# Decoder layer: x turned a batch ahead in attention; convolution's turns accumulate and its first products move

## The chip, the cores and the metric

One core of one Trainium2 chip. The metric is the device time of the whole program in microseconds (us), the median of repeated runs. Profiles are of one execution each.

## What is computed

A decoder layer on x of shape (16, 256, 512) in float32, in three stages, each behind a layer norm without weights:

```python
x = x + attention(layernorm(x), Wqkv, bqkv, Wo, bo)        # 16 heads of 32, rotary, causal softmax
x = x + longconv(ctx, ctx, layernorm(x), ssm_kernel, D)    # see below
x = x + moe(layernorm(x), gate_w, w1, b1, w2, b2)          # the 2 experts of 8 with the largest summed logits, gelu
```

The second stage sees the tensors as 32 heads of 8 channels. For each pair (i, j) of a head's channels kv = k_i * v_j is convolved causally with the head's 512 taps (by FFT in the reference, by matrix products with a band of taps here), D * kv is added, and the sum over i of the result times q_i is the output j. Here k and v are the same tensor (ctx), so only pairs i <= j are convolved.

## The kernel before

The stages follow each other on the one core: attention (`attention`, to about 770 us), convolution (`convolution`, to about 1246 us), experts (`experts`). In each, every engine has a program of its own, written out by hand, and the engines meet by semaphores alone; an engine that waits holds back all that stands behind it in its program. Products of float32 precision are made from three matmuls of high and low parts (`split_product`), so each operand is split: ScalarE copies the high part (rounded), VectorE or GpSimd subtracts it from the value to get the low part.

**Attention** handles 16 batches as a pipeline. `body(b0, b1, b2, b3)` is one round of 12 steps s = 0 to 11, and works on four batches at once: b0 (the batch ahead) is loaded and normalised, b1 is projected, b2 has its scores, exponentials and values, one unit of heads per step, and b3 is finished with the output projection. On TensorE a step holds the scores of a unit, the turn of the probabilities of the unit two steps back (`turn_probs`), every third step the turn of the inverse sums (`turn_inv`), then one item of `general`, then `values` of the unit three steps back. `general` (L622) holds, before: x of b1 turned in steps 0 and 1 (`turn_x`, L602), V of b1 projected in steps 2 and 10, Q and K in steps 3, 4, 7 and 9 (`QK_AT`), the output projection of b3 in 5 and 6. Results land in one of three PSUM banks `g_bank`. Behind each item follow: ScalarE's `xT_hi` (L394) and VectorE's `xT_lo` (L510) for turned x; for Q and K ScalarE's copy with bias (L401), VectorE's product with the sines (L519), GpSimd's product with the cosines and the sum (L317, L319), ScalarE's `r_hi` (L380), VectorE's `r_lo` (L486) and SyncE's loads into `q_stack` and `k_stack` (L238); for V ScalarE's copy (L409). `AFTER_QK` and `ROTATED` say in which steps those stand. VectorE also has the row maxima (L465), the normalise of y (L477, which `values` of the next group of heads waits for, as they share a bank), `yT_lo` (L481) and the layer norm of b0 (`norm_stats`, `norm_apply`), whose Newton steps run on GpSimd (`newton`, L282). GpSimd adds the output bias to the residual (L308).

**The convolution** handles 32 heads as a pipeline, one per step (`conv_schedule`). In step n TensorE turns ctx of head n + 2 (`front`), convolves blocks 1, 2 and 3 of head n (`conv`) and block 0 of head n + 1 (`split`), turns the sum of head n - 1 (`tail`), and turns the normalised rows for the experts of head n - 2 (`out`), whose logits come a step later (`last`). Block lb takes lb + 1 groups of matmuls and goes to one of two PSUM banks; VectorE multiplies each with q (`products`, L999) into `terms`. When the four blocks of a head are multiplied, VectorE adds halves of the first part of `terms` (the fold, L1032 and L1034, into `acc`), GpSimd adds the rest (L856, four adds) and then `acc` (L859), TensorE turns the sum and VectorE adds the residual to give `out_rows` (L1041). GpSimd also makes `kv_lo` (L863) of head n + 1, which block 0 of that head needs. The layer norm of the rows goes through VectorE (`bn_stats` L968, `bn_aggr` L972), ScalarE (`spreads`, L888), VectorE's reciprocal (`guess`) and ScalarE's Newton steps. VectorE's order in a step before: products 1; statistics of `mid_rows`; pairs of ctx (`make_pairs`, L1008); products 2 and 3; `bn_aggr`; fold; `out_rows`, its statistics; `zT_lo`; `bn_aggr`; products 0 of the next head; reciprocal. SyncE's order: `mid_rows`, `res_rows`, taps, `ctx_rows`, then the stores of `out_rows` and `zT`.

Of the kernel before, what the change touches and what calls it, by code (L numbers as in the profile page):

```python
# [19 lines left out]
F32 = mybir.dt.float32  # L20
# [8 lines left out]
P = 128  # L29
# [85 lines left out]
def attention(nc, x, Wqkv, bqkv, Wo, bo, cos_t, sin_t, ssm_kernel, ssm_D, x_mid, taps_d):  # L115
# [3 lines left out]
    with ExitStack() as ctx:  # L119
# [82 lines left out]
        QK_AT = (3, 4, 7, 9)  # L202
        AFTER_QK = (4, 5, 8, 10)
        ROTATED = (6, 7, 10)
# [61 lines left out]
        def _(pool):  # L266
# [36 lines left out]
            def body(b0, b1, b2, b3):  # L303
                for s in range(12):
                    if s == 3 and b3:
                        pool.wait_ge(res_loaded, b3.n * 16 + 16)
                        bo_both = view(bo_rows[:], 0, [[0, NT], [1, C]])
                        pool.tensor_tensor(x_res, x_res, bo_both, ALU.add).then_inc(res_biased, 1)  # L308
# [11 lines left out]
                    if s == 4 and b0:  # L320
                        newton(b0)
# [4 lines left out]
        def _(act):  # L326
# [55 lines left out]

            def body(b0, b1, b2, b3):
                for s in range(12):
# [5 lines left out]
                    if s in (1, 2) and b1:  # L390
                        t = s - 1
                        act.wait_ge(xt_done, b1.n * 2 + (t + 1))
                        ge(act, v_done, b1.n * 2)
                        act.activation(xT_hi[:, :, t * P:(t + 1) * P], bank[:].rearrange("p (k t) -> p k t", k=KT),  # L394
                                       ACT.Copy).then_inc(xt_hi_done, 1)
# [8 lines left out]
                    if s in (3, 11) and b1:  # L404
                        t = (3, 11).index(s)
                        act.wait_ge(v_done, b1.n * 2 + (t + 1))
                        if t == 0:
                            ge(act, pv_done, b1.n * 12 - 12)
                        act.activation(v_rows[b1.parity][:, t], bank[:].rearrange("p (h d) -> p h d", d=HD), ACT.Copy).then_inc(v_out, 1)  # L409
# [16 lines left out]
        def _(dve):  # L426
# [61 lines left out]

            def body(b0, b1, b2, b3):
                for s in range(12):  # L490
                    now = group_at(s, 6, b2, b3)
# [7 lines left out]
                    bank = g_bank[(s - 1) % 3]  # L499
# [7 lines left out]
                    if s in (1, 2) and b1:  # L507
                        dve.wait_ge(xt_hi_done, b1.n * 2 + s)
                        cols = slice((s - 1) * P, s * P)
                        dve.tensor_tensor(xT_lo[:, :, cols], bank[:].rearrange("p (k t) -> p k t", k=KT),  # L510
                                          xT_hi[:, :, cols].bitcast(F32), ALU.subtract).then_inc(xt_lo_done, 1)
# [23 lines left out]
        def _(pe):  # L535
# [14 lines left out]
            pe.wait_ge(w_lo_done, 10)  # L550
# [51 lines left out]
            def turn_x(b, t):  # L602
                pe.wait_ge(xn_done, b.n * 2 + (t + 1))
                for k in range(KT):
                    ins = pe.transpose(g_bank[t][:, k * P:(k + 1) * P], x_in[:, t, k * P:(k + 1) * P], ident[:])
                ins.then_inc(xt_done, 1)
# [15 lines left out]
            def general(s, b1, b3):  # L622
# [3 lines left out]
                if s == 0 and b1:  # L626
                    ge(pe, qk_out, b1.n * 4)
                    turn_x(b1, 0)
                if s == 1 and b1:
                    ge(pe, v_out, b1.n * 2)  # L630
                    turn_x(b1, 1)
                if s in (2, 10) and b1:
                    t = (2, 10).index(s)
                    if b3 and t == 0:
                        ge(pe, x_mid_done, b3.n * 2)
                    if t:
                        pe.wait_ge(qk_out, b1.n * 4 + 3)
                    pe.wait_ge(xt_lo_done, b1.n * 2 + (t + 1))
                    project_rows((xT_hi, xT_lo), (wT_hi, wT_lo), slice(t * P, (t + 1) * P), slice(2 * C, 3 * C), bank, v_done)
                if s in QK_AT and b1:  # L640
                    i = QK_AT.index(s)
                    pe.wait_ge(xt_lo_done, b1.n * 2 + 2)
                    if i == 2:
                        pe.wait_ge(qk_out, b1.n * 4 + 2)
                    if i == 3 and b3:
                        pe.wait_ge(x_mid_done, b3.n * 2 + 2)
                    project_qk(b1, i, bank)
                if s in (5, 6) and b3:
                    t = s - 5
                    if b1:  # L650
                        pe.wait_ge(qk_out, b1.n * 4 + 1) if t else pe.wait_ge(v_out, b1.n * 2 + 1)
# [6 lines left out]
            def body(b0, b1, b2, b3):  # L658
                for s in range(12):
# [9 lines left out]
                    general(s, b1, b3)  # L669
# [4 lines left out]

            schedule(pe, body)
# [73 lines left out]
def convolution(nc, x_mid, ctx_in, taps_d, gate_w, logits, x_out, zT_d):  # L749


    with ExitStack() as ctx:
# [48 lines left out]
        def _(sp):  # L801
            sp.dma_start(gate_rows[:], gate_w).then_inc(S["gate_loaded"], 16)

            def body(step):
                early, front, split, tail, out = (step.head(d) for d in (3, 2, 1, -1, -2))
                if front:
                    h = sp.snap(front.n)
                    ge(sp, S["mid_normed"], front.n - 1)
                    sp.dma_start(mid_rows[front.parity][:], mid_v[bass.ds(h * P, P), :]).then_inc(mid_loaded[front.parity], 16)
# [12 lines left out]
                if early:  # L822
# [3 lines left out]
                    sp.dma_start(ctx_rows[:], src).then_inc(S["ctx_loaded"], 16)  # L826
                if tail:
# [14 lines left out]
        def _(pool):  # L842
# [5 lines left out]
            def body(step):  # L848
                split, tail = (step.head(d) for d in (1, -1))
                if tail:  # L850
                    pool.wait_ge(S["acc_done"], tail.n + 1)
                    t = terms[tail.parity]
                    for j, (a, b) in enumerate(((5, 4), (7, 6), (5, 8), (5, 7))):
                        if j >= 2:
                            pool.wait_ge(S["half_summed"], tail.n * 5 + j)
                        pool.tensor_tensor(t[:, :, a * P:(a + 1) * P], t[:, :, a * P:(a + 1) * P],  # L856
                                           t[:, :, b * P:(b + 1) * P], ALU.add).then_inc(S["half_summed"], 1)
                    pool.wait_ge(S["half_summed"], tail.n * 5 + 4)
                    pool.tensor_tensor(t[:, :, 5 * P:6 * P], t[:, :, 5 * P:6 * P], acc[:, :, 0:P],  # L859
                                       ALU.add).then_inc(S["half_summed"], 1)  # L860
# [8 lines left out]
        def _(act):  # L869
# [18 lines left out]
            def spreads(step, front, tail):  # L888

                if front:  # L890
                    act.wait_ge(stats_chain[0], front.n * 2 + 2)
                if tail:
                    act.wait_ge(stats_chain[1], tail.n * 2 + 2)
# [602 lines left out]
```

## Time and profile before

| | us |
|---|---|
| median of 3 runs (lowest, highest) | 2663.52 (2662.64, 2666.98) |
| profiled execution | 2667.22 |
| its span | 2665.5 |
| TensorE busy in the span | 2491.2 (93%) |
| VectorE, ScalarE, GpSimd busy | 1121.0, 1136.7, 753.0 |

A view's times are in us from the span's start unless marked ns. PE is TensorE, DVE VectorE, ACT ScalarE, POOL GpSimd, SPq SyncE's queue of DMA issues. In a row of the timeline the first number is the start, the second how long the instruction (or the merged run of equal ones, xN) took, and in brackets stands how long the engine was idle before it and what ended that. L numbers are lines of the kernel.

### The profile page before, as it was taken

The page shows a single profiled execution, that of the slowest core. Times are in us where ns is not written, and L with a number is a line of the kernel's source. Part 1 is how long each engine was busy: PE and PEld are TensorE (multiplying, and loading weights), DVE is VectorE, ACT ScalarE, POOL GpSimd, SP SyncE. Part 2 cuts the span into 40 slices and gives each one's busy share as a digit, 9 for nine tenths or more (in the row PEclk, how much of TensorE's full clock was granted, in tenths as well). Part 3 has the DMA queues.
Part 4 walks back from the last instruction along what each step waited for, and adds up shares of the span by engine and source line. Part 5 has one row for each costly group of instructions (what it writes and reads, how often), then busy time and mean ns, then how long its engine had stood idle before and what let it go on. Part 6 is the DMA issues. An engine that isn't in the chain of part 4 may idle for free.

```text
span 2665.5 us, 42352 instructions
## 1 busy us (share of the span) xinstructions
PE 2491.2 (93%) x14600; PEld 2104.9 (79%) x14600; DVE 1121.0 (42%) x2009; ACT 1136.7 (43%) x2836; POOL 753.0 (28%) x707
## 2 busy tenths in 40 slices
PE   6999999999968888885999999999999999999998
PEld 5778787878757777784788888888888888888887
DVE  4555555555549888884422112211221122121221
ACT  3676667676756666663422222222222222222222
POOL 2444444444328888883000000000650000000000
PEclk8999999999979999997999999999999999999999
DMA  6575757575724454444421011110331011101100
GB/s 145 84 124 89 125 85 125 86 124 88 113 79 128 154 153 151 150 150 151 141 92 64 24 40 64 63 54 10 123 115 64 1 63 64 63 4 60 63 16 16
DMA packets 129939, 233.64 MB, mean 88 GB/s; under 512 B 12312, under 2 KB 20792, under 8 KB 129824
## 3 DMA queue, kind: packets, MB, share of 16 engines
q1 hardware_dynamic: 125104, 223.12, 34.2%
q0 software_dynamic: 2560, 8.39, 0.9%
q8 instruction: 79, 1.29, 0.2%
q10 hardware_dynamic: 2160, 0.53, 0.1%
q14 instruction: 36, 0.29, 0.0%
HBM read 131.18 MB, written 50.50 MB: 68 GB/s over the span
## 4 chain that ended last, share of the span: by engine, by line
PE 52%; DMA 0%; DVE 0%; ACT 0%; SPq 0%; issue 0%; DVEq 0%; ACTq 0%
PE moe_bank L744 17%; PE moe_bank L745 17%; PE moe_bank L746 17%; DMA w_stage<-in_w 0%; DVE w_lo L1376 0%; ACT L1320 0%; SPq L1243 0%; SPq L1247 0%; DVE x_rows L1407 0%; ACT w_hi L1306 0%; DVE h_lo L1390 0%; SPq L1235 0%; ACT hid L1320 0%; ACT h_hi L1324 0%; DVE tile_sum L1339 0%
## 5 line engine op out<-in xcount | busy, mean ns | idle before, releaser
L1390 DVE TENSOR_TENSOR h_lo<-hid,h_hi 128x512 fp32r<-128x512 f32 x256 | 183.4, 716 | 1080.7 <-ACT h_hi L1324 1080.7
L1320 ACT ACTIVATE hid<-moe_bank,b_cols 128x512 f32<-128x512 f32 x256 | 176.6, 690 | 1026.7 <-PE moe_bank L746 1026.7
L744 PE MATMUL moe_bank<-z_hi,w_hi 128*128 128x512 f32 x1024 | 399.7, 390 | 3.0 <-DVE w_lo L1376 3.0
L744 PE MATMUL moe_bank<-w_hi,h_hi 128*128 128x512 f32 x1024 | 399.0, 390 | 2.1 <-DVE h_lo L1390 2.1
L745 PE MATMUL moe_bank<-z_lo,w_hi 128*128 128x512 f32 x1024 | 399.3, 390 | 0.0
L746 PE MATMUL moe_bank<-z_hi,w_lo 128*128 128x512 f32 x1024 | 399.1, 390 | 0.0
L746 PE MATMUL moe_bank<-w_hi,h_lo 128*128 128x512 f32 x1024 | 398.9, 390 | 0.0
L745 PE MATMUL moe_bank<-w_lo,h_hi 128*128 128x512 f32 x1024 | 398.8, 389 | 0.0
L744 PE MATMUL conv_y<-kv_hi,taps_hi 128*128 128x320 f32 (+1 forms) x640 | 202.5, 316 | 78.5 <-DVE terms L999 54.4
L744 PEld LDWEIGHTS moe_bank<-z_hi,w_hi 128*128 128x128 f32 x1024 | 192.9, 188 | 43.1 <-issue 3.0
L744 PEld LDWEIGHTS moe_bank<-w_hi,h_hi 128*128 128x128 f32 x1024 | 192.5, 188 | 42.8 <-DVE h_lo L1390 2.8
L745 PEld LDWEIGHTS moe_bank<-z_lo,w_hi 128*128 128x128 f32 x1024 | 193.0, 188 | 40.1
L746 PEld LDWEIGHTS moe_bank<-z_hi,w_lo 128*128 128x128 f32 x1024 | 192.9, 188 | 40.1
L746 PEld LDWEIGHTS moe_bank<-w_hi,h_lo 128*128 128x128 f32 x1024 | 192.6, 188 | 40.0
L745 PEld LDWEIGHTS moe_bank<-w_lo,h_hi 128*128 128x128 f32 x1024 | 192.5, 188 | 39.8
L353 ACT ACTIVATE probs<-attn_bank,neg_max 128x128 f32<-128x128 f32 (+1 forms) x512 | 211.3, 431 | 9.4 <-DVE neg_max L465 9.3
L744 PEld LDWEIGHTS conv_y<-kv_hi,taps_hi 128*128 128x128 f32 x640 | 123.0, 192 | 92.2 <-DVE terms L999 83.4
L746 PE MATMUL conv_y<-kv_hi,taps_lo 128*128 128x320 f32 (+1 forms) x640 | 191.2, 299 | 0.0
L745 PE MATMUL conv_y<-kv_lo,taps_hi 128*128 128x320 f32 (+1 forms) x640 | 191.1, 299 | 0.0
L465 DVE TENSOR_REDUCE neg_max<-attn_bank 128x2 f32<-128x512 f32 (+1 forms) x192 | 132.2, 688 | 136.0 <-PE attn_bank L566 121.3
L856 POOL TENSOR_TENSOR terms<-terms 128x512 f32<-128x512 f32 x128 | 163.3, 1286 | 74.2 <-DVE acc L1034 69.2
L999 DVE TENSOR_TENSOR terms<-conv_y,qT 128x512 f32<-128x512 f32 (+2 forms) x384 | 170.6, 502 | 20.2 <-PE conv_y L746 19.8
(180 smaller groups left out, 4715.3 us busy)
## 6 DMA issues: line engine op xcount, KB each, us to landing
q_stack<-r_hi SPq DMA_DIRECT2D x64, 256.0 KB, 5.1
k_stack<-r_hi SPq DMA_DIRECT2D x64, 256.0 KB, 6.2
z_hi<-zT_d SPq DMA_DIRECT2D x16, 1024.0 KB, 7.7
z_lo<-zT_d SPq DMA_DIRECT2D x16, 1024.0 KB, 9.7
x_rows<-x_d SPq DMA_DIRECT2D x16, 1024.0 KB, 8.5
x_in<-in_x SPq DMA_DIRECT2D x16, 512.0 KB, 4.7
q_stack<-r_lo SPq DMA_DIRECT2D x32, 256.0 KB, 6.8
k_stack<-r_lo SPq DMA_DIRECT2D x32, 256.0 KB, 7.6
```

What stands on the lines that cost most here:

```text
L353: ins = act.activation(probs[:, u % 2, cols], s_bank[u % 2][:, cols], ACT.Exp, bias=neg_max[:, u, j:j + 1], accum_out=row_sum[:, qt, 4 * g ...
L465: dve.tensor_reduce(neg_max[:, u, 0:nh], s_bank[u % 2][:].rearrange("p (h k) -> p h k", h=nh), AX.X, ALU.max, negate=True).then_inc(neg_do ...
L744: pe.matmul(out, lhs[0], rhs[0], start=first, stop=False)
L745: pe.matmul(out, lhs[0], rhs[1], start=False, stop=False)
L746: return pe.matmul(out, lhs[1], rhs[0], start=False, stop=last)
L856: pool.tensor_tensor(t[:, :, a * P:(a + 1) * P], t[:, :, a * P:(a + 1) * P], t[:, :, b * P:(b + 1) * P], ALU.add).then_inc(S["half_summed" ...
L999: ins = dve.tensor_tensor(out, conv, m, ALU.mult)
L1320: act.activation(hid[:, j % 2, :], h_bank[j % 4][:], ACT.Gelu_apprx_tanh, bias=b1_cols[:, e, j:j + 1]).then_inc(h_bank_free, 1)
L1390: dve.tensor_tensor(h_lo[:, j % 2, :], hid[:, j % 2, :], h_hi[:, j % 2, :].bitcast(F32), ALU.subtract).then_inc(h_low, 1)
```

## The change

In attention:

- x of a batch is turned in steps 10 and 11 of the round before its own (of batch 0 ahead of the rounds), into the second and third bank. ScalarE's high part (`x_high`) and VectorE's low part (`x_low`) of the first half stand in step 11, those of the second half in step 0, on VectorE as the first thing of the step.
- V is projected in steps 0 and 4, Q and K in steps 1, 2, 7 and 9; the work behind them moves along (`AFTER_QK`, `ROTATED`, V's copies in 3 and 5).
- GpSimd's bias add moves from the start of step 3 to the end of step 4, the Newton steps from 4 to 5.

In the convolution:

- GpSimd's fifth add is gone. TensorE turns both parts, the sum of `terms` and `acc`, into the same place of the bank, the second accumulating on the first: eight turns where there were four. The fold now waits until the turns of the head before have read `acc`.
- VectorE's products of block 0 stand right behind the fold; both `bn_aggr` stand at the end of the step.
- `spreads` moves from the end of ScalarE's step to the next step, behind `kv_hi`; the reciprocal moves behind products 1 of the next step.
- SyncE loads `mid_rows` one head further ahead, behind `ctx_rows`.

Attention's part of the diff:

```diff
-QK_AT = (3, 4, 7, 9)
-AFTER_QK = (4, 5, 8, 10)
-ROTATED = (6, 7, 10)
+QK_AT = (1, 2, 7, 9)
+AFTER_QK = (2, 3, 8, 10)
+ROTATED = (4, 5, 10)
...
-            if s == 3 and b3:
-                pool.wait_ge(res_loaded, b3.n * 16 + 16)
-                bo_both = view(bo_rows[:], 0, [[0, NT], [1, C]])
-                pool.tensor_tensor(x_res, x_res, bo_both, ALU.add).then_inc(res_biased, 1)
...
-            if s == 4 and b0:
+            if s == 4 and b3:
+                pool.wait_ge(res_loaded, b3.n * 16 + 16)
+                bo_both = view(bo_rows[:], 0, [[0, NT], [1, C]])
+                pool.tensor_tensor(x_res, x_res, bo_both, ALU.add).then_inc(res_biased, 1)
+            if s == 5 and b0:
...
+    def x_high(b, t):
+        act.wait_ge(xt_done, b.n * 2 + (t + 1))
+        ge(act, qk_done, b.n * 4)
+        act.activation(xT_hi[:, :, t * P:(t + 1) * P], g_bank[1 + t][:].rearrange("p (k t) -> p k t", k=KT),
+                       ACT.Copy).then_inc(xt_hi_done, 1)
...
+    x_high(Batch(0, 0), 0)
...
-            if s in (1, 2) and b1:
-                t = s - 1
-                act.wait_ge(xt_done, b1.n * 2 + (t + 1))
-                ge(act, v_done, b1.n * 2)
-                act.activation(xT_hi[:, :, t * P:(t + 1) * P], bank[:].rearrange("p (k t) -> p k t", k=KT),
-                               ACT.Copy).then_inc(xt_hi_done, 1)
+            if s == 0 and b1:
+                x_high(b1, 1)
+            if s == 11 and b0:
+                x_high(b0, 0)
...
-            if s in (3, 11) and b1:
-                t = (3, 11).index(s)
+            if s in (3, 5) and b1:
+                t = (3, 5).index(s)
...
-                act.activation(v_rows[b1.parity][:, t], bank[:].rearrange("p (h d) -> p h d", d=HD), ACT.Copy).then_inc(v_out, 1)
+                act.activation(v_rows[b1.parity][:, t], g_bank[t][:].rearrange("p (h d) -> p h d", d=HD), ACT.Copy).then_inc(v_out, 1)
...
+    def x_low(b, t):
+        dve.wait_ge(xt_hi_done, b.n * 2 + (t + 1))
+        cols = slice(t * P, (t + 1) * P)
+        dve.tensor_tensor(xT_lo[:, :, cols], g_bank[1 + t][:].rearrange("p (k t) -> p k t", k=KT),
+                          xT_hi[:, :, cols].bitcast(F32), ALU.subtract).then_inc(xt_lo_done, 1)
...
+    x_low(Batch(0, 0), 0)
...
+            if s == 0 and b1:
+                x_low(b1, 1)
...
-            bank = g_bank[(s - 1) % 3]
...
-            if s in (1, 2) and b1:
-                dve.wait_ge(xt_hi_done, b1.n * 2 + s)
-                cols = slice((s - 1) * P, s * P)
-                dve.tensor_tensor(xT_lo[:, :, cols], bank[:].rearrange("p (k t) -> p k t", k=KT),
-                                  xT_hi[:, :, cols].bitcast(F32), ALU.subtract).then_inc(xt_lo_done, 1)
+            if s == 11 and b0:
+                x_low(b0, 0)
...
-    pe.wait_ge(w_lo_done, 10)
+    pe.wait_ge(w_lo_done, 11)
...
-            ins = pe.transpose(g_bank[t][:, k * P:(k + 1) * P], x_in[:, t, k * P:(k + 1) * P], ident[:])
+            ins = pe.transpose(g_bank[1 + t][:, k * P:(k + 1) * P], x_in[:, t, k * P:(k + 1) * P], ident[:])
...
-    def general(s, b1, b3):
+    def general(s, b0, b1, b3):
...
-        if s == 0 and b1:
-            ge(pe, qk_out, b1.n * 4)
-            turn_x(b1, 0)
-        if s == 1 and b1:
-            ge(pe, v_out, b1.n * 2)
-            turn_x(b1, 1)
-        if s in (2, 10) and b1:
-            t = (2, 10).index(s)
-            if b3 and t == 0:
-                ge(pe, x_mid_done, b3.n * 2)
+        if s in (0, 4) and b1:
+            t = (0, 4).index(s)
...
-                pe.wait_ge(qk_out, b1.n * 4 + 3)
+                pe.wait_ge(qk_out, b1.n * 4 + 1)
+            else:
+                ge(pe, qk_out, b1.n * 4)
...
-            pe.wait_ge(xt_lo_done, b1.n * 2 + 2)
+            if i == 0:
+                pe.wait_ge(xt_lo_done, b1.n * 2 + 2)
...
-                pe.wait_ge(qk_out, b1.n * 4 + 2)
+                pe.wait_ge(v_out, b1.n * 2 + 2)
...
+        if s == 10 and b0:
+            pe.wait_ge(qk_out, b0.n * 4 - 1)
+            turn_x(b0, 0)
+        if s == 11 and b0:
+            turn_x(b0, 1)
...
-                pe.wait_ge(qk_out, b1.n * 4 + 1) if t else pe.wait_ge(v_out, b1.n * 2 + 1)
+                pe.wait_ge(v_out, b1.n * 2 + 1) if t else pe.wait_ge(qk_out, b1.n * 4 + 2)
...
-            general(s, b1, b3)
+            general(s, b0, b1, b3)
...
+    turn_x(Batch(0, 0), 0)
+    turn_x(Batch(0, 0), 1)
```

The convolution's part, in the order SyncE, GpSimd, ScalarE, VectorE, TensorE:

```diff
-        if front:
-            h = sp.snap(front.n)
-            ge(sp, S["mid_normed"], front.n - 1)
-            sp.dma_start(mid_rows[front.parity][:], mid_v[bass.ds(h * P, P), :]).then_inc(mid_loaded[front.parity], 16)
...
+            ge(sp, S["mid_normed"], early.n - 1)
+            sp.dma_start(mid_rows[early.parity][:], mid_v[bass.ds(h * P, P), :]).then_inc(mid_loaded[early.parity], 16)
...
-                    pool.wait_ge(S["half_summed"], tail.n * 5 + j)
+                    pool.wait_ge(S["half_summed"], tail.n * 4 + j)
...
-            pool.wait_ge(S["half_summed"], tail.n * 5 + 4)
-            pool.tensor_tensor(t[:, :, 5 * P:6 * P], t[:, :, 5 * P:6 * P], acc[:, :, 0:P],
-                               ALU.add).then_inc(S["half_summed"], 1)
...
-    def spreads(step, front, tail):
...
-        if front:
-            act.wait_ge(stats_chain[0], front.n * 2 + 2)
-        if tail:
-            act.wait_ge(stats_chain[1], tail.n * 2 + 2)
+    def spreads(split, out):
...
+        if split:
+            act.wait_ge(stats_chain[0], split.n * 2 + 2)
+        if out:
+            act.wait_ge(stats_chain[1], out.n * 2 + 2)
...
+        if split or out:
+            spreads(split, out)
...
-        if front or tail:
-            spreads(step, front, tail)
...
-    def guess(step, split, out):
...
-        if split:
-            dve.wait_ge(S["mid_normed"], split.n + 1)
-        if out:
-            dve.wait_ge(S["out_normed"], out.n + 1)
-        dve.wait_ge(S["spread_done"], step.n + 3)
+    def guess(step, conv, last):
...
+        if conv:
+            dve.wait_ge(S["mid_normed"], conv.n + 1)
+        if last:
+            dve.wait_ge(S["out_normed"], last.n + 1)
+        dve.wait_ge(S["spread_done"], step.n + 2)
...
-        front, split, conv, tail, out = (step.head(d) for d in (2, 1, 0, -1, -2))
+        front, split, conv, tail, out, last = (step.head(d) for d in (2, 1, 0, -1, -2, -3))
...
+        if split or out:
+            guess(step, conv, last)
...
-        if front:
-            norm_mean_var(front, 0)
...
-            ge(dve, S["half_summed"], conv.n * 5)
+            ge(dve, S["acc_turned"], conv.n)
...
+        if split:
+            products(split, 0)
...
+        if front:
+            norm_mean_var(front, 0)
...
-        if split:
-            products(split, 0)
-        if front or tail:
-            guess(step, split, out)
...
-            pe.wait_ge(S["half_summed"], tail.n * 5 + 5)
+            pe.wait_ge(S["half_summed"], tail.n * 4 + 4)
+            pe.wait_ge(S["acc_done"], tail.n + 1)
...
-                ins = pe.transpose(out_bank[:, k * P:(k + 1) * P], terms[tail.parity][:, k, 5 * P:6 * P], ident[:])
+                t = terms[tail.parity][:, k]
+                for n, rows in enumerate((t[:, 5 * P:6 * P], acc[:, k, 0:P])):
+                    ins = pe.matmul(out_bank[:, k * P:(k + 1) * P], rows, ident[:], start=(n == 0), stop=(n == 1), is_transpose=True)
...
```

## Rows read from the trace of the kernel before

**Rows 1.** Windows: us, busy of PE, PEld, DVE, ACT, POOL, granted clock, DMA share, GB/s.
```profile
770.00:1246.00 476.00, 368.12 (x2692) 352.27 (x2692) 388.67 (x749) 282.84 (x671) 368.75 (x194) 0.95 0.46 141
1000.00:1100.00 100.00, 82.47 (x627) 79.42 (x627) 87.82 (x169) 63.01 (x149) 85.16 (x44) 1.00 0.50 154
```

**Rows 2.** Waits of the whole span: waiting for whom, us in total, times, longest.
```profile
PE conv_y L744 <- DVE terms L999: 54.4, 30, 3.0
...
DVE conv_stats L968 <- DMA mid_rows<-x_mid: 41.2, 28, 3.2
...
PE attn_bank L538 <- DVE xT_lo L510: 16.6, 15, 1.4
```

**Rows 3.** Timeline of GpSimd in the convolution: one early kv_lo, one steady step.
```profile
809.62 5.06 POOL L863 TENSOR_TENSOR kv_lo<-pairs,kv_hi 128x2304 fp32r<-128x2304 f32 x1
...
1007.50 5.26 POOL L856 TENSOR_TENSOR terms<-terms 128x512 f32<-128x512 f32 x4 [1.88 <-DVE acc L1034]
1012.85 1.29 POOL L859 TENSOR_TENSOR terms<-terms,acc 128x512 f32<-128x512 f32 x1
1014.08 5.18 POOL L863 TENSOR_TENSOR kv_lo<-pairs,kv_hi 128x2304 fp32r<-128x2304 f32 x1
```

**Rows 4.** Timeline of VectorE in the convolution.
```profile
811.54 4.22 DVE L1032 TENSOR_TENSOR acc<-terms 128x1024 f32<-128x1024 f32 x1
...
1009.35 1.32 DVE L999 TENSOR_TENSOR terms<-conv_y,qT 128x512 f32<-128x512 f32 x3
...
1013.54 0.69 DVE L968 BATCH_NORM_STATS2 conv_stats<-mid_rows 128x6 f32<-128x512 f32 x1 [1.55 <-DMA mid_rows<-x_mid]
...
1018.99 1.36 DVE L1032 TENSOR_TENSOR acc<-terms 128x1024 f32<-128x1024 f32 x1
...
1026.94 0.69 DVE L968 BATCH_NORM_STATS2 conv_stats<-mid_rows 128x6 f32<-128x512 f32 x1 [1.30 <-DMA mid_rows<-x_mid]
```

**Rows 5.** Timeline of TensorE: block 3 begins, then turns of two kinds.
```profile
1000.42 0.39 PE L744 MATMUL conv_y<-kv_hi,taps_hi 128*128 128x320 f32 x1
...
1003.70 0.60 PE L1109 MATMUL conv_bank<-conv_ident,terms 128*128 128x128 f32 x4
1004.13 0.60 PE L1067 MATMUL conv_bank<-conv_ident,z_rows 128*128 128x128 f32 x4
```

**Rows 6.** Timeline of ScalarE and of SyncE's queue, the turn of a step.
```profile
1009.47 0.29 ACT L894 ACTIVATE half_var<-conv_mean_var,minus_half_eps 128x2 f32<-128x2 f32 x1 [3.20 <-DVE conv_mean_var L972]
...
1010.06 2.13 ACT L909 ACTIVATE kv_hi<-pairs 128x2304 fp32r<-128x2304 f32 x1
...
1012.62 0.33 SPq L821 DMA_DIRECT2D taps_lo<-taps_d  x1
1012.83 0.60 ACT L919 ACTIVATE pairs<-conv_bank 128x512 f32<-128x512 f32 x1
```

**Rows 7.** DMA issues from 850 to 1150 us: KB each, median us to landing.
```profile
taps_lo<-taps_d SPq DMA_DIRECT2D x22, 256.0 KB, 5.3
```

**Rows 8.** Timelines of four engines in attention, steps 11 to 2 of a steady round.
```profile
411.14 1.27 POOL L319 TENSOR_TENSOR q_rot<-q_rot,q_sin 128x512 f32<-128x512 f32 x1
...
411.31 0.42 DVE L477 TENSOR_TENSOR y_norm<-attn_bank,inv_rows 128x256 f32<-128x256 f32 x1 [0.66 <-ACT inv_rows L366]
...
412.44 0.63 ACT L380 ACTIVATE r_hi<-q_rot 128x512 fp32r<-128x512 f32 x1 [0.26 <-POOL q_rot L319]
...
412.69 0.43 PE L591 MATMUL attn_bank<-probsT,v_rows 128*32 128x128 f32 x8
...
416.76 0.69 DVE L510 TENSOR_TENSOR xT_lo<-attn_bank,xT_hi 128x512 fp32r<-128x512 f32 x1
...
417.59 0.47 PE L538 MATMUL attn_bank<-wT_hi,xT_hi 128*128 128x512 f32 x1 [1.11 <-DVE xT_lo L510]
```

**Rows 9.** Timelines of GpSimd and TensorE in attention's fill (batch 0).
```profile
42.57 1.26 POOL L317 TENSOR_TENSOR q_rot<-q_rot,cos_s 128x512 f32<-128x512 f32 x1
...
54.81 0.58 PE L561 MATMUL attn_bank<-mask_b,ident_b 128*128 128x512 bf16 x1 [3.74 <-DMA k_stack<-r_lo]
```

## The prediction

> **What bounds the kernel now.** I began with the page's 40 slices: TensorE is busy nine tenths nearly everywhere, and falls to eight only in a middle stretch. The windows say how much: from 770 to 1246 us, the convolution, TensorE works 368 of 476 us, and in a steady 100 us of it 82.5, VectorE 87.8, GpSimd 85.2, at a granted clock of 1.00 [rows 1]. The experts after 1246 us aren't touched by the change and keep their time. So two places can give: the idle sixth of the convolution, and whatever attention still waits for.
>
> Next the waits [rows 2]. Attention's TensorE waits once a batch for `xT_lo`, 16.6 us in 15 times. In the convolution it waits 54.4 us for VectorE's `terms`, and VectorE itself 41.2 us, 28 times, for the load of `mid_rows`. That last row invites the reading "VectorE is the bound, and its load comes late". I read the timeline before believing it.
>
> On GpSimd one step is four adds, a fifth with `acc`, `kv_lo`, then 1.88 us idle until VectorE's second fold add [rows 3]. 1007.50 to the end of `kv_lo` at 1014.08 + 5.18 = 1019.26 is 11.76 us; with 1.88 idle 13.64 us. On VectorE the first fold add (L1032) starts at 1018.99, before `kv_lo` ends, and ends 1020.35, 1.09 after it. Early in the stage it starts at 811.54, takes 4.22, and ends 815.76: again 1.08 after a `kv_lo` that ends at 809.62 + 5.06 = 814.68 [rows 3, 4]. So this add, which has two SBUF operands, doesn't run beside GpSimd's: it waits for it. The step is a ring: fold, four adds, fifth add, `kv_lo`, fold. It closes in 13.6 us whatever VectorE does in between. VectorE's own work is shorter: between two `bn_stats` of `mid_rows`, 1013.54 and 1026.94, lie 13.40 us, of which 1.30 is the wait for the load: 12.10 [rows 4]. The late load sits in slack that the ring leaves, and removing it alone would buy nothing.
>
> The Trainium skill ("SBUF — State Buffer", SBUF: two separate sides) states this as an exclusive lock held for a whole instruction between a VectorE operation with two SBUF inputs and a GpSimd one. By that rule both ends of the fold add follow, and the trace agrees (1.09 and 1.08 us after `kv_lo`); by the wait rows alone the step would fall to 12.10 and the stage by 1.5 x 30 = 46 us. The sum below stands on the rows.
>
> **Convolution, part by part.** *Fifth add removed.* GpSimd's step loses 1014.08 - 1012.85 = 1.23 us [rows 3], and these lie on the ring. The new ring is 13.64 - 1.23 = 12.41, above VectorE's 12.10, so the ring still ends the step, with 0.3 to spare. 30 intervals between the 31 folds of the full steps: -37 us. The last head's chain is rid of the add too: -1.
>
> *Four more turns on TensorE.* Four take 0.43 us (1003.70 to the next group at 1004.13) [rows 5]. Four more add as much; if accumulating pairs didn't overlap at all, 8 x 0.27 = 2.2, or 1.7 more. No row suggests less than zero. TensorE's work per step is 0.8247 x 13.64 = 11.25, so 11.7 (at worst 13.0). I take 0.43, since it is the same instruction form. The fold now waits for these turns, which follow the third block of products on the queue; VectorE spends 1.3 us on that block's products meanwhile [rows 4], so this wait is hidden.
>
> *Block 0's products behind the fold.* The same three operations, about 2 us earlier on VectorE (ahead of `out_rows`, its statistics and `zT_lo`, 0.7 each). TensorE's wait of 54.4 / 30 = 1.8 us a step for `terms` [rows 2] should fall below 1; this makes room for the turns. Queued behind them are now those three, 1.3 later; their readers come a step later.
>
> *Statistics and `spreads` moved.* ScalarE's `kv_hi` (2.13) no longer stands behind `spreads`, which waited 3.20 for `bn_aggr` [rows 6]. It can now run in that idle time. Call T0 the end of the last `bn_aggr`. `spreads` ends by T0 + 0.6, copies and squares of k take 1.3 more (1012.1 to 1013.43) [rows 6]: T0 + 1.9. VectorE reaches the pairs, which need them, after products (1.3), reciprocal and `bn_stats` (0.7), at T0 + 2.1. Cost 0; if the cover were gone, each tenth late is a tenth on 12.1, free up to 0.3.
>
> *`mid_rows` one step ahead.* SyncE issues it behind `ctx_rows`, waiting for the normalised q at about T0 + 5.5; behind it stand only stores whose data come later. The load is a step early: its wait goes, worth 0 by the above. But `taps_lo`, now issued 3.2 us after T0 (1012.62 against 1009.47, when `bn_aggr` releases ScalarE) and landing 5.3 after that [rows 6, 7], moves up by only an issue slot, 0.3 or more: T0 + 8.2 at the latest. TensorE wants it earlier: block 3 can start when block 1's products end, T0 + 1.35, takes 3.28 (1000.42 to 1003.70), and four groups of turns 1.7 more [rows 5]: T0 + 6.4. If it waits till 8.2, there remain before the next block 3 is through: block 0 (a quarter of block 3, 0.8), one group of turns 0.4, blocks 1 and 2 (4.1), the logits (0.9 to 1.3, what the blocks and turns leave of 11.25) and block 3 (3.3), 9.5 to 9.9 us, which end at 17.7 to 18.1. VectorE wants block 3 once pairs and block 2's products are done, 12.4 + 5.3 = 17.7. That just fits, or costs up to 0.4 a step; a load 0.5 later than this worst case would make the step 12.9.
>
> Sum of the stage: -38 us. Bounds: -42 (entry faster too) and -22 (step of 12.9 to 13).
>
> **Attention.** The turns of x move to steps 10 and 11, V to 0 and 4, Q/K to 1 and 2; TensorE's work is the same. The wait of 1.11 at step 2 [rows 8] goes. What is late next? I followed step 0. VectorE now has `x_low` of the second half ahead of everything else there, the normalise of y (L477) included, and `values` of unit 9 needs that normalise. `x_low` waits for ScalarE's `x_high`, which stands behind `r_hi`, which waits for GpSimd's rotation, unchanged: it starts 411.14 and takes 1.27 (end 412.41). Then `r_hi` 0.63 from 412.44, `x_high`, a copy of the same size, 0.63, `x_low` 0.69, normalise 0.42 [rows 8]: 414.8, less 0.1 for starts that overlap: 414.7. TensorE was at that `values` at 412.69; now V (step 10 to step 0) still stands ahead of it and one more group of turns, 0.43 [rows 5, 8], with gaps 0.5: 413.2. So it stands 1.5 us at step 0 instead of 1.11 at step 2. Part of the 1.5 may show at V, waiting for the first `x_low`; the sum is the same. 14 x 0.4 = +6. Bounds: 0 if the order costs nothing new, giving -17; double, +22.
>
> The bias add on GpSimd, now at step 4, falls beside `y_low` and `r_lo`, which have two SBUF operands and can be shut out as above. `y_low` is wanted a heavy step later; I cost it at 0, at worst a microsecond a batch.
>
> Fill: Newton's steps ran on GpSimd ahead of the second rotation, which started at 42.57; TensorE waited till 54.81 for the `k_stack` load behind it [rows 9]. They now come after: -2.5. Drain: with the turns and V gone, light steps follow each other where ScalarE sets the pace: +2. Attention +5.
>
> **The rivals.** *Attention's waits really go* (the normalise comes in time): -17 - 2 there, 2607. Against it: the chain of five durations.
> *Something else closes the convolution's step at 12.9 to 13* (taps, TensorE's turns, a late square): 30 x 0.6 = 18 back, 2648. For it: the fits of 0.1 to 0.3 above.
> *The convolution gives nothing*: the ring isn't what I think, or another wait takes 1.2 us a step. Then only attention's +5 is left, within or just above 0.2%: 2665. Against it: the two ends of the fold add, and the 1.88 after them.
> *Slower*: `kv_hi` now stands ahead of `spreads`. If q's copies, which precede it, end less than 2.1 us before T0, it runs after T0, and `spreads`, squares and pairs slip by up to 2.05: a step of 14.15, +0.5 x 30 = +15, with attention 2684. I place the copies at T0 + 7.6 of 12.4, 4.8 before; it decides only if they are 2.7 late.
>
> **How the numbers follow.** The profiled execution took 2667.2 us, its span 2665.5; 2667.2 - 38 + 5 = 2634.2. The median shown is 3.7 lower, which I subtract: 2630.5, and I say 2630. Chances: forecast 0.62 (own range 2620 to 2640), attention gains 0.13, step of 12.9 0.15, nothing 0.04, slower 0.06. A range of 2609 to 2648 leaves out less than 2 in 10. What can be told from no change is about 0.2%, 5.3 us: faster 0.90, within 0.04, slower 0.06.
>
> **What would show it.** Right: GpSimd's idle time stays 1.88 a step, its step is 12.4; no wait for `mid_rows`; TensorE waits for `terms` mostly gone, some for taps; fold ends still 1.1 after `kv_lo`. In attention, the wait on L510 smaller and a new one of `values` (L591 here) on the normalise of y. Wrong: a step of 12.1 (no ring), or near 13 (the wait ahead of block 0 tells which), or less than 1.1 us of TensorE waits a batch.

## The result, and the profile after

The change made the kernel slower: 2683.24 us median (2681.02 to 2684.36) against 2663.08 (2661.42 to 2666.98), a ratio of 1.0073, 95% interval 1.0055 to 1.0090. I had said 2630, and given "slower" 0.06. The profiled execution's span is 2679.3 us, 13.8 more than before's. L numbers below are lines of the run's own kernel.

Two windows of after, and one of before that stands for attention (columns as in [rows 1]):

```profile
100.00:700.00 600.00, 553.24 (x4363) 452.78 (x4362) 348.96 (x598) 369.12 (x1225) 227.35 (x303) 0.97 0.61 98
1000.00:1100.00 100.00, 93.35 (x717) 90.18 (x715) 96.38 (x186) 68.03 (x160) 82.93 (x42) 1.00 0.58 168
```

```profile
100.00:700.00 600.00, 584.47 (x4759) 482.60 (x4758) 347.62 (x651) 403.70 (x1342) 246.07 (x328) 1.00 0.63 105
```

In the convolution TensorE's busy time went from 82.5 to 93.4 of 100 us [rows 1], in attention from 584 to 553 of 600 us, and there its granted clock fell to 0.97. The convolution's second fold add marks where each stage begins and ends; the rows give count, min/median/max in ns, first and last start. Before, then after:

```profile
L1034 DVE TENSOR_TENSOR acc<-acc x32: 691/692/694, 802.2 to 1225.9; 128x512 f32<-128x512 f32 x32
```

```profile
L1043 DVE TENSOR_TENSOR acc<-acc x32: 691/692/694, 861.1 to 1244.1; 128x512 f32<-128x512 f32 x32
```

From first to last the 31 steps took 423.7 us before and 383.0 after: 40.7 won, a step of 12.36 (12.31 in the steady part). But the first fold starts 58.9 us later, so that much was lost ahead of it. What follows the last fold is 4.4 shorter; I did not follow why. 58.9 - 40.7 - 4.4 = 13.8.

**The convolution after**, GpSimd's and VectorE's timelines, which answer to [rows 3, 4]:

```profile
1010.51 5.30 POOL L868 TENSOR_TENSOR terms<-terms 128x512 f32<-128x512 f32 x4 [1.89 <-DVE acc L1043]
1015.76 5.17 POOL L872 TENSOR_TENSOR kv_lo<-pairs,kv_hi 128x2304 fp32r<-128x2304 f32 x1
1022.82 5.30 POOL L868 TENSOR_TENSOR terms<-terms 128x512 f32<-128x512 f32 x4 [1.89 <-DVE acc L1043]
```

```profile
1014.99 0.67 DVE L977 BATCH_NORM_STATS2 conv_stats<-mid_rows 128x6 f32<-128x512 f32 x1
...
1020.74 1.27 DVE L1041 TENSOR_TENSOR acc<-terms 128x1024 f32<-128x1024 f32 x1
1022.05 0.69 DVE L1043 TENSOR_TENSOR acc<-acc 128x512 f32<-128x512 f32 x1
```

The fifth add is gone, the 1.89 idle is still there, and the fold ends at 1022.01, 1.08 after `kv_lo` (1020.93): the same ring, one add shorter. No wait stands before `bn_stats`.

**Attention after.** TensorE's waits in the whole span (us in total, times, longest):

```profile
PE attn_bank L550 <- DVE yT_lo L487: 36.4, 15, 2.7
PE conv_bank L1076 <- DMA ctx_rows<-in_ctx: 25.5, 28, 4.7
PE attn_bank L603 <- DVE y_norm L483: 11.5, 15, 1.2
...
PE attn_bank L550 <- DVE xT_lo L498: 8.5, 15, 1.0
```

The last two are the ones the prediction spoke of. The first is new: the output projection waits once a batch for y's low part. What VectorE does before that, in a steady batch, beside GpSimd:

```profile
409.10 1.71 DVE L531 TENSOR_TENSOR q_sin<-q_rot,sin_s 64x512 f32<-64x512 f32 x2
...
412.05 0.42 DVE L440 BATCH_NORM_AGGREGATE mean_var<-stats 128x2 f32<-128x6 f32 x2
...
412.35 1.28 POOL L315 TENSOR_TENSOR q_rot<-q_rot,q_sin 128x512 f32<-128x512 f32 x1
412.50 1.15 DVE L442 TENSOR_SCALAR var_eps<-mean_var 128x2 f32<-128x2 f32 x1
...
413.59 2.35 POOL L319 TENSOR_TENSOR w_stage<-w_stage,bo_rows 128x1024 f32<-128x1024 f32 x1
...
413.69 2.27 DVE L444 TENSOR_SCALAR newt<-var_eps 128x2 int32<-128x2 int32 x1
...
415.99 0.17 DVE L447 TENSOR_SCALAR rstd<-newt 128x2 int32<-128x2 int32 x1
416.09 0.69 DVE L471 TENSOR_REDUCE neg_max<-attn_bank 128x2 f32<-128x512 f32 x1
...
416.70 0.48 DVE L487 SCALAR_TENSOR_TENSOR yT_lo<-y_norm,bias_v,yT_hi 128x256 fp32r<-128x256 f32 x1
...
417.32 0.47 PE L550 MATMUL attn_bank<-woT_hi,yT_hi 128*128 128x512 f32 x1 [2.58 <-DVE yT_lo L487]
```

An operation on two numbers per partition takes 2.27 us: it starts 0.10 behind GpSimd's bias add (L319, ends 415.94) and ends with it. The one before it (L442) ends with GpSimd's sum (L315, ends 413.63). The groups of lines (busy us, mean ns, idle) show it in every batch, after and before:

```profile
L444 DVE TENSOR_SCALAR newt<-var_eps 128x2 int32<-128x2 int32 x16 | 30.1, 1881 | 0.5
L442 DVE TENSOR_SCALAR var_eps<-mean_var 128x2 f32<-128x2 f32 x16 | 17.9, 1116 | 0.6
```

```profile
L438 DVE TENSOR_SCALAR newt<-var_eps 128x2 int32<-128x2 int32 x16 | 2.7, 170 | 0.6
...
L436 DVE TENSOR_SCALAR var_eps<-mean_var 128x2 f32<-128x2 f32 x16 | 2.7, 170 | 0.6
```

Behind the wait comes a second loss, in windows of this batch:

```profile
414.50:417.30 2.80, 0.24 (x3) 0.02 (x2) 2.77 (x5) 0.48 (x3) 2.05 (x4) 1.00 0.00 0
417.30:418.80 1.50, 1.48 (x6) 1.23 (x7) 1.49 (x3) 1.50 (x6) 0.84 (x4) 0.97 0.00 0
418.80:421.50 2.70, 2.70 (x7) 1.67 (x5) 0.32 (x1) 1.72 (x7) 1.35 (x6) 0.50 0.99 163
```

TensorE idles 2.6 us; 1.5 us after it starts again its clock is at the lower of its two levels (0.50, 1.2 GHz). It isn't so in each batch: from one bias add's start to the next it is 49.3 to 49.6 us in a batch with the lower clock, 47.9 to 48.0 in one without. A fall costs 1.5 us, and of the 12 batches whose add starts between 169 and 707 us 8 had one.

### The profile page after: what moved, and what is told of

Read it like the earlier page. It is cut to its first block, busy times and chain, and to the rows that moved or that the text cites. A ratio compares the mean times of both kernels' runs of the same rounds, so it can differ in the third digit from the quotient of the medians.

```text
span 2679.3 us, 42504 instructions
## 1 busy us (share of the span) xinstructions
PE 2516.6 (94%) x14728; PEld 2125.6 (79%) x14728; DVE 1155.4 (43%) x2009; ACT 1135.5 (42%) x2836; POOL 716.4 (27%) x675
## 4 chain that ended last, share of the span: by engine, by line
PE 52%; DMA 0%; DVE 0%; ACT 0%; SPq 0%; issue 0%; DVEq 0%; ACTq 0%
PE moe_bank L758 17%; PE moe_bank L759 17%; PE moe_bank L760 17%; DMA w_stage<-in_w 0%; DVE w_lo L1389 0%; ACT L1333 0%; SPq L1256 0%; SPq L1260 0%; DVE x_rows L1420 0%; ACT w_hi L1319 0%; DVE h_lo L1403 0%; SPq L1248 0%; ACT hid L1333 0%; ACT h_hi L1337 0%; DVE tile_sum L1352 0%
## 5 line engine op out<-in xcount | busy, mean ns | idle before, releaser
L758 PEld LDWEIGHTS moe_bank<-w_hi,h_hi 128*128 128x128 f32 x1024 | 192.2, 188 | 41.2 <-DVE h_lo L1403 1.4
L758 PE MATMUL conv_y<-kv_hi,taps_hi 128*128 128x320 f32 (+1 forms) x640 | 198.8, 311 | 12.1 <-POOL kv_lo L872 5.3
L313 POOL TENSOR_TENSOR q_rot<-q_rot,cos_s 128x512 f32<-128x512 f32 x64 | 82.7, 1292 | 343.8 <-DVE q_sin L531 343.8
```

The lines of the kernel that those rows point to most:

```text
L313: pool.tensor_tensor(q_rot[:, i % 2], q_rot[:, i % 2], cos2, ALU.mult).then_inc(cos_done, 1)
L758: pe.matmul(out, lhs[0], rhs[0], start=first, stop=False)
```

## The experiments

All are timed beside runs of the kernel before on the same chip (medians 2664.6 to 2665.6 us).

**The two halves.** e1: before's attention, after's convolution. e2: the other way round.

> The attention of before with the convolution of after. If the convolution's step fell from 13.67 to 12.36 us as the trace shows (first to last second-fold add 423.7 against 383.0 us) and nothing of it was given back, this takes 2663 - 38 to 41 = 2622 to 2625 us. If the loss of the whole came from the convolution or from its entry and exit (the transfers that it moves), it takes 2655 or more.

> The attention of after with the convolution of before. My theory: attention alone lost 58 us (the first fold add stands at 861.05 us instead of 802.24), so 2663 + 58 = 2721 us, ratio about 1.022, and the two halves add up: e1 + e2 - before = after within 5 us. Rival, an interaction of the two (code or transfers of one part that disturb the other): e2 below 2700 and the sum doesn't close.

e1: **2620.55 us** (ratio 0.9836, 0.9819 to 0.9854). e2: **2717.69** (1.0214, 1.0188 to 1.0239). The convolution's part is worth 45 us (in e1's trace the folds take 385.0 us, 38.7 less than before's, and the first stands at 799.3, 2.9 earlier), attention's costs 52. The sum is +7 where after shows +20, so it misses by 13 where I had allowed 5. Of these 13, 8.5 are seen: in e2 the first fold stands at 852.6 and not at 861.1, though its attention is the same code with the same wait of 2.6. Its batches are 47.9 us long but for four of 49.3 to 49.5: in this execution the clock fell less often, with the same instructions. e2's own runs spread over 13 us (2716 to 2729). The other 4 to 5 us I can't place; an effect of one part on the other isn't excluded for them.

**The bias add, cut or moved.** e3 leaves it in place, but only 2 columns wide, so most of the bias is missing from the result:

```diff
-    pool.tensor_tensor(x_res, x_res, bo_both, ALU.add).then_inc(res_biased, 1)
+    pool.tensor_tensor(x_res[:, 0, 0:2], x_res[:, 0, 0:2], bo_rows[:, 0:2], ALU.add).then_inc(res_biased, 1)
```

> After, with GpSimd's bias add cut from 128 x 1024 elements to 128 x 2 (leaves most of the output projection's bias out of the result); its place, its waits and its signal stay. Theory 1, the add shuts VectorE's small tensor_scalars of the statistics out for its 2.35 us: the one on the variance takes about 0.2 instead of 2.27 us, the wait of 2.57 us a batch for y's low part is gone or below 0.7, and with it the time at the lower clock behind it: 15 x 2.6 = 39 us, with the clock 45 to 58, so 2625 to 2644. Theory 2, the new order of x_low, V and Q/K is what costs: 2680 to 2684. Theory 3, loads that land later: the same 2680 to 2684.

e4 keeps it whole, behind Newton's steps:

```diff
-                    if s == 4 and b3:
+                    if s == 5 and b0:
+                        newton(b0)
+                    if s == 5 and b3:
                         pool.wait_ge(res_loaded, b3.n * 16 + 16)
...
-                    if s == 5 and b0:
-                        newton(b0)
```

> After, with the bias add whole but behind Newton's steps on GpSimd instead of ahead of them, so that the small tensor_scalars are through before it starts. Theory 1: the wait for y's low part falls below 1 us, 2625 to 2650; the add now stands beside maxima and y's low part (PSUM sources), which it should not hold up. If it is GpSimd's sheer load, or any 2.35 us more on it in this stretch, that costs: 2670 to 2684 as after.

e3: **2636.75** (0.9897, 0.9880 to 0.9913). e4: **2637.97** (0.9903, 0.9887 to 0.9920). The same gain of some 46 us over after, with the add cut to nearly nothing (there L443, the int32 operation that is L444 in after, takes 0.17) or whole, so GpSimd's amount of work is no cause: it is where the add stands. e4's timeline, VectorE and GpSimd:

```profile
390.40 1.27 POOL L315 TENSOR_TENSOR q_rot<-q_rot,q_sin 128x512 f32<-128x512 f32 x1
390.55 1.15 DVE L442 TENSOR_SCALAR var_eps<-mean_var 128x2 f32<-128x2 f32 x1
...
391.73 0.17 DVE L444 TENSOR_SCALAR newt<-var_eps 128x2 int32<-128x2 int32 x1
...
396.96 2.40 POOL L321 TENSOR_TENSOR w_stage<-w_stage,bo_rows 128x1024 f32<-128x1024 f32 x1
...
397.58 0.69 DVE L471 TENSOR_REDUCE neg_max<-attn_bank 128x4 f32<-128x512 f32 x1 [0.22 <-PE attn_bank L575]
...
398.19 0.19 DVE L477 RECIPROCAL inv_sum<-row_sum 128x8 f32<-128x8 f32 x1
```

L444 takes 0.17 once no GpSimd operation runs beside it; L442, still beside the sum, takes 1.15, and 0.46 us a batch of the wait is left (6.0 us in 13 times). And the add at its new place delays neither the maxima nor the reciprocal: both have their usual length inside its 2.40 us. So being shut out depends on VectorE's instruction. The Trainium skill ("SBUF — State Buffer", Who interferes with whom) has `tensor_scalar` among the operations that can take the pair of ports shared with GpSimd, and `tensor_reduce` not. The traces agree: the `tensor_scalar` grew from 0.17 to 1.15 and 2.27, the `tensor_reduce` stayed at 0.69. My expectation counted y's low part among the operations with PSUM sources; it reads two SBUF tiles (`y_norm`, `yT_hi`), and e4 doesn't test it, as it ends at 393.1, before the add starts.

**VectorE's side of it.** e5 leaves GpSimd alone and moves the statistics:

```diff
-                    if s == 3 and b0:
+                    if s == 5 and b0:
                         norm_stats(b0)
```

> After, with VectorE's statistics of the next x two steps later (step 5 instead of 3); the bias add on GpSimd stays whole and where the change put it. Theory 1, the two meet by their places and what is shut out are the small tensor_scalars in front of maxima: with these gone from step 3 the wait for y's low part is gone too (0 to 0.5 us a batch), 2620 to 2645 us, as in the run with the add behind Newton's steps (2638) less its 0.46 us a batch. Rival, the add holds up VectorE's work in this stretch whatever it is (maxima, y's low part): 2670 to 2684.

**2632.18** (0.9869, 0.9853 to 0.9886). Both small operations take 170 ns, and TensorE's waits from 100 to 700 us are:

```profile
PE attn_bank L603 <- DVE y_norm L483: 10.3, 14, 0.8
PE attn_bank L550 <- DVE xT_lo L498: 6.9, 13, 0.6
```

The wait for y's low part is gone, and a batch takes 45.1 us. So it is the meeting of the two, and either side can avoid it. The add still meets an operation here: `r_lo` (L492), which has two SBUF operands, takes 2.30 us beside it (390.21 to 392.51, the add 389.10 to 391.96) where its median is 0.69. TensorE doesn't wait for that one. Of the two operations the prediction named, then, `r_lo` can indeed be shut out, and here that costs TensorE nothing.

**Back to the old place.** e6 puts the add alone where before had it, at the start of step 3:

```diff
+                    if s == 3 and b3:
+                        pool.wait_ge(res_loaded, b3.n * 16 + 16)
+                        ...
                     now = group_at(s, 3, b2, b3)
...
-                    if s == 4 and b3:
-                        ...
```

> After, with the bias add alone put back to where before had it, ahead of everything in step 3. If that place is good by itself, 2638 as in the run behind Newton's steps. By theory 1 it now meets VectorE's product with the sine (two SBUF operands, 1.7 us) and delays it by up to 1.7, and the statistics and y's low part behind it: a wait of 0.9 to 2.2 us a batch instead of 2.57, 2650 to 2678 us.

**2666.37** (1.0000, 0.9991 to 1.0010), 17 us less than after and 28 more than e4. The place is no good by itself: in the new order another operation stands beside it.

```profile
399.59 2.37 POOL L308 TENSOR_TENSOR w_stage<-w_stage,bo_rows 128x1024 f32<-128x1024 f32 x1
400.37 3.17 DVE L531 TENSOR_TENSOR q_sin<-q_rot,sin_s 64x512 f32<-64x512 f32 x2
...
405.23 1.11 DVE L442 TENSOR_SCALAR var_eps<-mean_var 128x2 f32<-128x2 f32 x1
...
407.90 0.47 PE L550 MATMUL attn_bank<-woT_hi,yT_hi 128*128 128x512 f32 x1 [1.88 <-DVE yT_lo L487]
```

The sine products take 3.17 instead of the 1.71 they had in after, 1.46 more, and L442 is still held by GpSimd's sum as in e4, where that left a wait of 0.46. Together 1.9, and the projection waits 1.88. Here a batch takes 47.2 us, and 48.8 in the 5 of 13 where the clock fell.

**x's second low half.** e7 is e4 with that operation of step 0 behind the normalise, the maxima and the rotation's low part:

```diff
                 for s in range(12):
-                    if s == 0 and b1:
-                        x_low(b1, 1)
...
                     if s == 11 and b0:
                         x_low(b0, 0)
+                    if s == 0 and b1:
+                        x_low(b1, 1)
```

> The run with the add behind Newton's steps (2638 us), and x's second low half in step 0 moved behind normalise, maxima and the rotation's low part. By the prediction's chain of step 0 the wait of values for the normalise of y (0.79 us a batch) comes from that low half standing ahead of it: it goes, at most 0.3 of it comes back as a wait of the first Q/K for the low half: 2638 - 15 x 0.5 to 0.8 = 2626 to 2631. If the wait comes from elsewhere (GpSimd's rotation): 2636 to 2640, with y's wait unchanged.

**2628.85** (0.9857, 0.9840 to 0.9873). The wait of `values` for the normalise is gone from the trace, and nothing came in its place: 9 us less than e4.

**The convolution's edits apart.** e8: before, with only the load of `mid_rows` a step early.

> Before, with only the load of mid_rows one step early. The prediction's reading: VectorE's 1.3 to 1.5 us wait for it, 28 times, goes and buys nothing, since the step is a ring through GpSimd's adds: first to last second-fold add stays at 31 x 13.6 = 422 us, 2660 to 2666 us. The reading by the wait rows (the load is what the step waits for): 423.7 - 30 x 1.5 = 379 us, 2620 us.

**2666.18** (1.0000, 0.9990 to 1.0009), folds 801.7 to 1226.8: nothing, as the ring reading had it, though the wait it removes was 41.2 us [rows 2].

e9: e1 plus a fifth GpSimd add per head, which TensorE's turn waits for as it did before:

```diff
+                    pool.tensor_tensor(t[:, :, 6 * P:7 * P], t[:, :, 6 * P:7 * P], t[:, :, 8 * P:9 * P],
+                                       ALU.add).then_inc(S["half_summed"], 1)
```

> The attention of before and the convolution of after (2620.5 us), plus a fifth GpSimd add of the same size per head into columns that nobody reads any more (its sum is used by nothing). The ring reading: the step grows by the add, 1.2 us, from 12.36 to 13.6, 31 x 1.2 = 37 us: 2655 to 2660 us, first to last second-fold add 420 us. If the gain came from the other edits (block 0's products early, the statistics, the load) and GpSimd has room: 2620 to 2626.

**2655.72** (0.9967, 0.9955 to 0.9980). GpSimd's timeline:

```profile
1009.66 5.15 POOL L860 TENSOR_TENSOR kv_lo<-pairs,kv_hi 128x2304 fp32r<-128x2304 f32 x1
1016.69 5.29 POOL L854 TENSOR_TENSOR terms<-terms 128x512 f32<-128x512 f32 x4 [1.88 <-DVE acc L1031]
1021.94 1.30 POOL L856 TENSOR_TENSOR terms<-terms 128x512 f32<-128x512 f32 x1
1023.18 5.13 POOL L860 TENSOR_TENSOR kv_lo<-pairs,kv_hi 128x2304 fp32r<-128x2304 f32 x1
```

From one `kv_lo` to the next it is 13.52 us: 1.2 more on GpSimd lengthens the step by 1.2 (12.31 in after), with all other edits in place and the idle time unchanged.

e10: before, with only the fifth add replaced by the accumulating turns.

> Before, with only the fifth add gone and the eight accumulating turns in its place; block 0's products, the statistics and the load of mid_rows stay where they were. If the ring alone ends the step, 12.4 us: 2624 to 2630. If what the other edits move ends it next, it stops earlier: VectorE's 12.10 plus its wait for the late load 1.3 is 13.4, TensorE's 11.7 plus its wait of 1.8 for the products is 13.5: 2654 to 2660. I hold the second for likelier: the order edits would then be what lets the ring close.

**2659.81** (0.9982, 0.9972 to 0.9991). Its timelines of VectorE and GpSimd:

```profile
1011.65 0.69 DVE L965 BATCH_NORM_STATS2 conv_stats<-mid_rows 128x6 f32<-128x512 f32 x1 [1.55 <-DMA mid_rows<-x_mid]
...
1025.22 0.69 DVE L965 BATCH_NORM_STATS2 conv_stats<-mid_rows 128x6 f32<-128x512 f32 x1 [1.69 <-DMA mid_rows<-x_mid]
```

```profile
1019.04 5.25 POOL L856 TENSOR_TENSOR terms<-terms 128x512 f32<-128x512 f32 x4 [3.06 <-DVE acc L1031]
```

GpSimd's idle time grew by 1.2, just what the add took: the ring through GpSimd no longer ends the step, and something else holds it at 13.4 to 13.6. VectorE's work of 12.1 plus its wait for the load makes that much, and TensorE's 11.7 plus its wait for `terms`, 2.1 us a step here, comes near it too; which of the three edits left out (products, statistics, load) would free it was not run. The gain of 5 us is one of medians: the ten runs lie at 2658 to 2659 or at 2663 to 2664 but for one, and the profiled one is the longest, with folds from 801.3 to 1226.9, no shorter than before's. The load's edit alone brings 0, the add's alone at most these 5 us, and the whole part 45.

**Towards a better kernel.** e11 is e7 with the statistics in step 5; e12 adds to it x's first low half ahead of the maxima:

```diff
+                    if s == 11 and b0:
+                        x_low(b0, 0)
                     if b2:
                         maxima(b2, s)
...
-                    if s == 11 and b0:
-                        x_low(b0, 0)
```

> After with three moves in attention: the bias add behind Newton's steps, x's second low half late in step 0 (these two gave 2628.85), and the statistics in step 5. The wait of 0.46 us a batch for y's low part is left of the small tensor_scalar that still stands behind GpSimd's sum (1.15 us): it goes, 2629 - 15 x 0.46 = 2622 us. If the statistics in step 5 meet the bias add, now there too: 2629 or more.

> The kernel of the run e11 with x's first low half ahead of the maxima in step 11 (0.69 us earlier), for the last wait left, 0.53 us a batch: 2622 - 8 = 2614 us, the fastest of all. Against it: the maxima come 0.69 later and ScalarE's exponentials, which wait for them, with them; then 2618 to 2626.

e11: **2619.31** (0.9831, 0.9814 to 0.9847). e12: **2607.98** (0.9790, 0.9774 to 0.9806), the fastest, 2.1% under before and 2.8% under after, and 6 below the 2614 I expected: a batch became 0.6 shorter for a wait of 0.53, the rest I can't place. Its window of attention:

```profile
100.00:700.00 600.00, 600.00 (x4889) 496.62 (x4889) 364.27 (x666) 411.27 (x1374) 244.90 (x333) 1.00 0.68 109
```

No wait of TensorE is left there. The steady batch, from one bias add's start to the next: before 44.85 on average, after 47.9 or 49.4, e4 45.8, e5 45.1, e7 45.0, e11 44.3, e12 43.65.

## Why the prediction was wrong

**The step that failed** stands in two sentences: "The bias add on GpSimd, now at step 4, falls beside `y_low` and `r_lo`, which have two SBUF operands and can be shut out as above. `y_low` is wanted a heavy step later; I cost it at 0, at worst a microsecond a batch." It has three faults.

1. The place. The add runs straight behind the sum of rotation (1), which the respread projections had brought to step 3, and so beside the next x's statistics. I moved the add against the old neighbours. The diff has the new ones in `AFTER_QK`, the steps in which GpSimd rotates (2, 3 for 4, 5).
2. Who can be shut out. I looked only for operations with two SBUF operands. L442 and L444 have one source and two numbers per partition, 0.17 us each in before; they took 1.15 and 2.27. The Trainium skill names `tensor_scalar` for this in the section cited above; the prediction used only the half of its rule on two inputs. By the lengths in before's trace the worst case was GpSimd's sum (1.27 [rows 8]) plus its bias add (L308, 2.41), up to 3.7 us on VectorE.
3. Who waits. I bounded the delay by `y_low`'s own slack. The delay sits ahead of the maxima, and `y_low` stands behind them in VectorE's program; so it reached TensorE with 2.57 us a batch.

Then there is the lower clock behind the wait, which had no term at all: 1.5 us in each batch with a fall. Attention's account per batch, from before's 44.85: wait for y +2.57, the other two waits 1.28 for 1.09 = +0.2, the clock +1.0 on average (8 of 12), together 48.6; the starts from 169.4 to 707.0 show 48.9. The remaining 0.3 I can't place; e4 has it too (45.8 with waits that make 0.7 more than before's), e5 doesn't.

**What held.** *The convolution*: -38 forecast, -41 in the folds (31 intervals where I had counted 30) and -45 in e1's median; the step 12.36 for 12.41, the idle 1.89, fold 1.1 behind `kv_lo`, no wait for `mid_rows`. The ring is shown by e9 and e8. "Removing it alone would buy nothing" holds before the change (e8). But I priced the fifth add at the whole -37 by itself, and the other edits at 0; e10 shows at most 5 us for it without them. The wait for `terms` is 0.8 us from 880 to 1240 us. Taps waited 4.3 us in 8 steps there: the tight fit I worried about was met. A wait of the ctx turns for their load, 0.7 us a step, I hadn't foreseen; the ring hides it. *Values*: 1.5 us a batch forecast for the waits in sum, 1.28 measured, the cause as I chained it (e7). With the wait for y away (e5) a batch takes 45.1 for 44.85, +4 over 15, and the first fold stands at 809.9, 7.7 later than before's: attention's +5 would nearly have stood. e5 as a whole, the change without the collision, took 2632, near the 2630 forecast, partly by luck: in its trace the folds take 386.4 us, 37 less than before's, the first comes 8 later where I had said 5, and what follows the last is 4 shorter, which I had not forecast. *Fill*: wrong in sign. TensorE got past the first `k_stack` wait at 58.33 and not at 54.81 [rows 9], 3.5 late instead of 2.5 early. e5 has it at 55.09, so 3.2 of that are the statistics' place again; the 2.5 I had forecast to win don't show there either.

**The rivals.** "Slower" gave 2684, within 1 us of the 2683.24 measured, and that is luck: it stood on `kv_hi` stretching the convolution's step to 14.15, and the step was 12.36. "The convolution gives nothing" gave 2665 and was wrong too: it gave 41. The microsecond a batch that I allowed for the failed step makes 15 us; after less e5 is 51 us, 3.4 a batch.

## What to carry to other kernels

When a change moves an operation on GpSimd, or moves VectorE's work past one, write out both engines' new timelines and look at each pair that overlaps: here a `tensor_scalar` of two numbers per partition between SBUF tiles was held until GpSimd's instruction ended (1.15 and 2.27 us for 0.17), as operations with two SBUF operands were (the sine products 3.17 for 1.71, `r_lo` 2.30 for 0.69), while the maxima, which read PSUM, kept their 0.69 and the reciprocal its 0.19. Find the delay's price at the next wait of the bound engine on anything that stands behind it in VectorE's program, not at the operation's own reader, and count the lower clock that followed waits of 1.9 and 2.6 us here. And where several edits meet in one ring, ask for each what ends the step next once it is made: here one alone was worth 0, one at most 5, all together 45.

## What the runs showed that I had not expected

A `tensor_scalar` on 128x2 numbers took 2.27 us instead of 0.17 beside a GpSimd add of 2.35. A TensorE wait of 2.6 us was followed by the 0.50 clock in 8 of 12 batches in after, and in 4 of 13 in e2, with the same attention code and the same wait; a wait of 1.88 (e6) was followed by it in 5 batches of 13, one of 0.8 (e5) in none. Each fall cost 1.5 to 1.6 us. What decides whether a batch is hit stays open: no run held the wait and changed only its time.
